# Set-up of the first image: order of the loads, three load semaphores, group norm first, another place for the staged feed-forward matrix

### What does this kernel compute?

```python
x = x + conv_block(group_norm(x))      # 1x1 convolutions, 2x2 convolutions, state-space scans over
                                       # three resolutions in two directions, gate, 1x1 convolution out
t = to_tokens(x)
t = t + attention(layer_norm(t))       # 8 heads, softmax(q k^T / 8) v, projection
t = t + feed_forward(layer_norm(t))    # haar transform, interpolate 256 -> 512, fc1, gelu, fc2, inverse haar
x = from_tokens(t)

# group_norm, 32 groups of 16 channels
m, s = mean(g), var(g)
v = (g - m) / sqrt(s + 1e-5)
# conv block, the head of it
xz = conv1x1(v, in_w, in_b);  x, z = split(xz);  f1 = conv1x1(x, c1_w, c1_b)
```

### What does the change do?

The first image is loaded first, then what the convolution fold needs (counted on `conv_in`), then what the feed-forward fold needs (on `hidden_in`), then the other 14 (on `weights_in`). `S_FC1` moves to words 30720 to 38911. VectorE does the group norm of the first image ahead of everything but four memsets; TensorE's two group-mean products come after the convolution fold. The bias product with `proj` moves behind the feed-forward fold, into another PSUM bank. The loop isn't touched.

```diff
@@ -291,7 +291,7 @@
         S_INW = region(0, [DT, C])
         S_C1 = region(1024, [DT, D])
         S_U = region(1536, [CT, D])
-        S_FC1 = region(2560, [CT, HID])
+        S_FC1 = region(30720, [CT, HID])
         S_SEL = region(10752, [N_STATE, P])
         S_NEG = region(14848, [P])
         S_PROJ = region(15104, [CT, C])
@@ -306,6 +306,8 @@
 
 
         weights_in = sem("weights_in")
+        conv_in = sem("conv_in")
+        hidden_in = sem("hidden_in")
         consts_set = sem("consts_set")
         setup_pe = sem("setup_pe")
         setup_act = sem("setup_act")
@@ -463,41 +465,43 @@
 
 
         SETUP_DVE, SETUP_ACT, SETUP_PE, CONSTS = 4, 9, 10, 18
-        W_ALL = 16 * 20
+        W_ALL = 16 * 14
 
 
         with nc.Block() as block:
             @block.sync
             def _(sp):
+                load_ahead(sp, gn_first, t["x"][0])
+                for dst, src in [(gmat[:], t["gmat"]), (S_INW, t["in_x"]), (S_C1, t["c1"]), (vecs[:], t["vecs"])]:
+                    sp.dma_start(dst, src).then_inc(conv_in, 16)
+                for dst, src in [(S_U, t["up"]), (S_FC1, t["fc1"])]:
+                    sp.dma_start(dst, src).then_inc(hidden_in, 16)
                 for dst, src in [
-                    (S_INW, t["in_x"]), (S_C1, t["c1"]), (S_U, t["up"]), (S_FC1, t["fc1"]), (vecs[:], t["vecs"]), (ident[:], t["ident"]),
-                    (gmat[:], t["gmat"]), (S_SEL[0:96], t["sel"]), (S_NEG, t["neg"]), (mask4[:], t["mask4"]),
-                    (wz[:], t["in_z"]), (wout[:], t["out"]), (wqkv[:], t["qkv"]), (S_PROJ, t["proj"]),
-                    (xw[1][:], t["xw1"]), (xw[2][:], t["xw2"]), (xw[3][:], t["xw3"]),
-                    (dtw[1][DT_ROW:DT_ROW + R_DT, :], t["dtw1"]), (dtw[2][DT_ROW:DT_ROW + R_DT, :], t["dtw2"]),
-                    (dtw[3][DT_ROW:DT_ROW + R_DT, :], t["dtw3"]),
+                    (ident[:], t["ident"]), (S_PROJ, t["proj"]), (S_SEL[0:96], t["sel"]), (S_NEG, t["neg"]), (mask4[:], t["mask4"]),
+                    (wz[:], t["in_z"]), (xw[1][:], t["xw1"]), (dtw[1][DT_ROW:DT_ROW + R_DT, :], t["dtw1"]),
+                    (xw[2][:], t["xw2"]), (dtw[2][DT_ROW:DT_ROW + R_DT, :], t["dtw2"]),
+                    (xw[3][:], t["xw3"]), (dtw[3][DT_ROW:DT_ROW + R_DT, :], t["dtw3"]), (wout[:], t["out"]), (wqkv[:], t["qkv"]),
                 ]:
                     sp.dma_start(dst, src).then_inc(weights_in, 16)
-                load_ahead(sp, gn_first, t["x"][0])
                 sp.wait_ge(setup_dve, SETUP_DVE)
                 sp.wait_ge(setup_act, SETUP_ACT)
-                sp.wait_ge(setup_pe, SETUP_PE)
+                sp.wait_ge(setup_pe, SETUP_PE + 1)
             @block.tensor
             def _(pe):
 
-                pe.wait_ge(weights_in, W_ALL)
+                pe.wait_ge(conv_in, 64)
                 for ct in range(CT):
                     for m in range(DT):
                         mm = pe.matmul(ps[:, ct, 0:D], S_INW[:, m, P * ct:P * ct + P], S_C1[:, m, :], start=m == 0, stop=m == DT - 1)
                 mm.then_inc(setup_pe, 1)
                 for o in range(DT):
                     for m in range(DT):
-                        pe.matmul(ps[:, 4, o:o + 1], S_C1[:, m, P * o:P * o + P], vec("in_bx", m), start=m == 0, stop=m == DT - 1)
-                for o in range(CT):
-                    for m in range(CT):
-                        mm = pe.matmul(ps[:, 4, 2 + o:3 + o], S_PROJ[:, m, P * o:P * o + P], vec("v_b", m), start=m == 0, stop=m == CT - 1)
+                        mm = pe.matmul(ps[:, 4, o:o + 1], S_C1[:, m, P * o:P * o + P], vec("in_bx", m), start=m == 0, stop=m == DT - 1)
                 mm.then_inc(setup_pe, 1)
-                pe.wait_ge(setup_dve, 1 + 1)
+                for k in range(2):
+                    group_means(pe, gn_first, k, 5)
+                pe.wait_ge(setup_dve, 2)
+                pe.wait_ge(hidden_in, 32)
                 for j in range(DT):
                     for h in range(4):
                         if j == 1 and h == 0:
@@ -506,24 +510,26 @@
                             mm = pe.matmul(ps[:, h, :], S_U[:, ct, P * j:P * j + P], S_FC1[:, ct, BANK * h:BANK * h + BANK],
                                            start=ct == 0, stop=ct == CT - 1)
                         mm.then_inc(setup_pe, 1)
+                pe.wait_ge(weights_in, W_ALL)
+                for o in range(CT):
+                    for m in range(CT):
+                        mm = pe.matmul(ps[:, 7, o:o + 1], S_PROJ[:, m, P * o:P * o + P], vec("v_b", m), start=m == 0, stop=m == CT - 1)
+                mm.then_inc(setup_pe, 1)
                 pe.wait_ge(consts_set, CONSTS)
-                for k in range(2):
-                    group_means(pe, gn_first, k, 5)
 
             @block.scalar
             def _(act):
                 nc.scalar.preload_act_table_set(EXP_AND_LN)
-                act.wait_ge(weights_in, W_ALL)
-                act.wait_ge(consts_set, CONSTS)
+                group_std(act, gn_first, 5)
                 for h in range(4):
                     act.wait_ge(setup_pe, 3 + h)
                     nc.scalar.activation(w1[:, 0, BANK * h:BANK * h + BANK], ps[:, h, :], ACT.Copy).then_inc(setup_act, 1)
                 for h in range(4):
                     act.wait_ge(setup_pe, 7 + h)
                     nc.scalar.activation(w1[:, 1, BANK * h:BANK * h + BANK], ps[:, h, :], ACT.Copy).then_inc(setup_act, 1)
+                act.wait_ge(conv_in, 64)
                 a, n = VEC["Al1"][0], 96
                 nc.scalar.activation(vecs[:, a:a + n], vecs[:, a:a + n], ACT.Exp).then_inc(setup_act, 1)
-                group_std(act, gn_first, 5)
 
             @block.vector
             def _(dve):
@@ -531,6 +537,12 @@
                 nc.vector.memset(ones_c[:], 1.0 / C).then_inc(consts_set, 1)
                 nc.vector.memset(ones_d[:], 1.0 / D).then_inc(consts_set, 1)
                 nc.vector.memset(cm_other[:], -1.0 / D).then_inc(consts_set, 1)
+                group_norm(dve, gn_first, 5)
+                dve.wait_ge(setup_pe, 1)
+                nc.vector.tensor_copy(wf[:], ps[:, 0:4, 0:D]).then_inc(setup_dve, 1)
+                dve.wait_ge(setup_pe, 2)
+                a = VEC["c1_b"][0]
+                nc.vector.tensor_tensor(f1_b[:], ps[:, 4, 0:2], vecs[:, a:a + 2], ALU.add).then_inc(setup_dve, 1)
                 dve.wait_ge(weights_in, W_ALL)
                 dve.wait_ge(consts_set, 3)
                 nc.vector.tensor_tensor(cm_same[:], ident[:], ones_d[:], ALU.subtract).then_inc(consts_set, 1)
@@ -548,19 +560,13 @@
                 nc.vector.tensor_copy(sel[:], S_SEL[0:96]).then_inc(consts_set, 1)
                 nc.vector.tensor_copy(neg[:], S_NEG).then_inc(consts_set, 1)
                 nc.vector.memset(maxima[:], 0.0).then_inc(consts_set, 1)
-                dve.wait_ge(setup_pe, 1)
-                nc.vector.tensor_copy(wf[:], ps[:, 0:4, 0:D]).then_inc(setup_dve, 1)
-                dve.wait_ge(setup_pe, 2)
-                a = VEC["c1_b"][0]
-                nc.vector.tensor_tensor(f1_b[:], ps[:, 4, 0:2], vecs[:, a:a + 2], ALU.add).then_inc(setup_dve, 1)
+                dve.wait_ge(setup_pe, SETUP_PE + 1)
                 a = VEC["proj_b"][0]
-                nc.vector.tensor_tensor(o_b[:], ps[:, 4, 2:6], vecs[:, a:a + 4], ALU.add).then_inc(setup_dve, 1)
+                nc.vector.tensor_tensor(o_b[:], ps[:, 7, 0:4], vecs[:, a:a + 4], ALU.add).then_inc(setup_dve, 1)
                 dve.wait_ge(setup_act, SETUP_ACT)
                 a = VEC["Al1"][0]
                 nc.vector.tensor_scalar(vecs[:, a:a + 96], vecs[:, a:a + 96], -1.0, None, ALU.mult).then_inc(setup_dve, 1)
                 dve.wait_ge(setup_dve, SETUP_DVE)
-                dve.wait_ge(setup_pe, SETUP_PE)
-                group_norm(dve, gn_first, 5)
                 dve.wait_ge(*gn_first["dve"](20))
```

### What does the profiler show before the change?

How to read it: one execution, slowest core, us unless ns; L and a number is a source line. 1 busy time by engine, 2 the same in 40 slices (tenths; PEclk the granted TensorE clock), 3 DMA queues, 4 the chain that set the end, 5 groups by cost and what they waited for, 6 DMA issues and landing times. The chain is left out here.

```text
span 6379.0 us, 51312 instructions
## 1 busy us (share of the span) xinstructions
PE 5589.8 (88%) x17632; PEld 2508.9 (39%) x17632; DVE 4374.9 (69%) x5690; ACT 2516.8 (39%) x3268; POOL 3076.5 (48%) x1460
## 2 busy tenths in 40 slices
PE   6879988799888998789987899878998789987899
PEld 3343443434434344343433434334343344433434
DVE  3985649866497665966559675596656967479574
ACT  2533335333353333534335333453334534244332
POOL 1863518534285442844438353383534825258352
PEclk9999999999999999999999999999999999999999
DMA  3420024100241002410024100240003400034001
GB/s 130 145 77 0 1 87 145 70 1 21 77 144 60 0 27 82 144 50 0 27 90 145 40 1 27 100 148 27 1 27 110 152 14 1 27 123 142 10 1 40
DMA packets 101754, 401.01 MB, mean 63 GB/s; under 512 B 11464, under 2 KB 12512, under 8 KB 96864
## 3 DMA queue, kind: packets, MB, share of 16 engines
q1 hardware_dynamic: 101440, 397.20, 17.5%
HBM read 379.16 MB, written 17.99 MB: 62 GB/s over the span
## 5 line engine op out<-in xcount | busy, mean ns | idle before, releaser
L1608 POOL TENSOR_TENSOR arena<-arena 128x1024 f32<-128x1024 f32 x512 | 1206.0, 2360 | 1538.6 <-DVE arena L1337 1379.0
L1636 POOL TENSOR_TENSOR arena<-arena 128x1024 f32<-128x1024 f32 x448 | 1079.7, 2410 | 1483.4 <-ACT arena L1264 1430.6
L1337 DVE TENSOR_TENSOR_SCAN arena<-arena,ps 128x512 f32<-128x512 f32 x1024 | 1268.6, 1239 | 0.2
L692 PE MATMUL ps<-arena,ident 128*128 128x512 f32 x2048 | 988.5, 602 | 18.3 <-POOL arena L1608 18.3
L1077 ACT ACTIVATE arena<-arena,vecs 128x1024 f32<-128x1024 f32 x512 | 587.3, 1147 | 639.6 <-DVE arena L1337 636.5
L1264 ACT ACTIVATE arena<-ps 128x1024 f32<-128x1024 f32 x512 | 519.7, 1025 | 665.7 <-PE ps L877 647.7
L1480 DVE TENSOR_REDUCE maxima<-ps 128x1 f32<-128x1024 f32 x512 | 607.6, 1221 | 241.9 <-PE ps L854 237.3
L1317 DVE TENSOR_TENSOR ps<-arena,ps 128x512 f32<-128x512 f32 x1024 | 689.4, 674 | 33.3 <-PE ps L667 29.3
L667 PE MATMUL ps<-scans,sel 96*128 96x512 bf16 x1024 | 377.6, 399 | 364.9 <-DVE arena L1337 338.8
L875 PE MATMUL ps<-qk_parts 128*128 128x512 f32 x2048 | 621.1, 425 | 24.8 <-DVE arena L1493 14.8
L887 PE MATMUL ps<-arena 128*64 128x512 f32 x2048 | 522.3, 611 | 0.0
(11 more groups left out here) (162 smaller groups left out, 7363.1 us busy)
## 6 DMA issues: line engine op xcount, KB each, us to landing
arena<-c_rows SPq DMA_DIRECT2D x552, 512.0 KB, 3.6
arena<-in_x SPq DMA_DIRECT2D x34, 1024.0 KB, 8.8
arena<-in_fc SPq DMA_DIRECT2D x8, 2048.0 KB, 13.4
out<-arena SPq DMA_DIRECT2D x32, 512.0 KB, 2.8
arena<-in_proj SPq DMA_DIRECT2D x9, 1024.0 KB, 4.8
scans<-in_c SPq DMA_DIRECT2D x8, 1024.0 KB, 5.5
arena<-in_c SPq DMA_DIRECT2D x8, 1024.0 KB, 8.6
arena<-in_fc SPq DMA_DIRECT2D x1, 4096.0 KB
```

What stands on the lines that cost most here:

```text
L692: mm = pe.matmul(out, ident[:], HC[:, u % 3, BANK * k:BANK * k + BANK], start=False, stop=n == N_STATE - 1)
L1337: ins = nc.vector.tensor_tensor_scan(h[:, cs][:, w], DECAY[:, u % 2, cs][:, w], ring(t)[:, w], start, ALU.mult, ALU.add)
L1608: ins = nc.gpsimd.tensor_tensor(HC[:, u % 3, :], H[:, u % 3, :], CB[:, j % 3, :], ALU.mult)
L1636: nc.gpsimd.tensor_tensor(sums, PR[:, 0, :] if kt == 1 else sums, PR[:, i % 4, :], ALU.add).then_inc(den_pool.sem, 1)
```

### What were the times without the change?

| | before |
|---|---|
| median of 3 runs | 6375.31 us |
| lowest and highest | 6374.62 and 6388.23 us |
| the profiled execution's own time | 6380.64 us |
| its span | 6379.0 us |
| mean granted TensorE clock | 0.969 |
| busy share PE, DVE, ACT, POOL | 88%, 69%, 39%, 48% |
| first load issued | 0.75 us |
| first matrix product of the set-up | 37.35 us |
| first matrix product of the loop | 93.47 us |

### Faster or slower?

The edit saved 0.58% of the run time.

| | before | changed |
|---|---|---|
| median, runs beside the changed kernel | 6386.67 us (5 runs, 6374.62 to 6388.23) | 6345.26 us (5 runs, 6343.34 to 6348.39) |
| median, second series on one chip | 6374.99 us (20 runs, 6369.40 to 6383.07) | 6345.99 us (4 runs, 6343.25 to 6355.51) |
| span of the profiled execution | 6379.0 us | 6346.7 us |
| first matrix product of the set-up | 37.35 us | 12.78 us |
| first product of the feed-forward fold | 49.97 us | 26.32 us |

The changed kernel is faster by half a per cent: the ratio is 0.9942, 95% interval 0.9927 to 0.9956. The second series gives 0.9952, 0.9935 to 0.9969.

The account below looks back on a forecast made before the run. The set-up was taken as one serial chain that nothing else overlaps; its steps summed to a loop start at 61.5 instead of 93.5 us, 32 us earlier, and 6375.3 - 32.5 = 6343 us, between 6335 and 6352.

Parts of the forecast that it names:

- One wait for 20 loads held TensorE for 37.35 us: Set-up start: all engines wait 37.35 us for the last of 20 loads; the other 14 loads would cost nothing.
- The group norm off the tail: Set-up end: group norm runs alone from 81.15 to 92.78 us; moved forward, it takes some 5 us, to 23.5.
- The times of landing: Set-up loads at some 370 GB/s: image near 8 us, convolution weights near 10.5, feed-forward matrices near 23.
- the stretch from the convolution weights to the fold: Set-up from 10.5 to about 25 us: convolution fold 6.3, first bias product 1, group norm some 5, `wf` and `f1_b` 1.4.
- The feed-forward fold: Set-up on TensorE: starts at about 25 us, takes 30.1 us with its gap, to 55.1.
- The moved bias product: Set-up behind the feed-forward fold: adds at most 5.41 us, to 60.5.
- A TensorE that enters the loop at the full clock: Loop entry: this or a faster bias product may add 1 to 3 us to the gain.
- The way to the other side: Loop: clock lower by half a per cent after a denser start costs about 28 us, giving 6371 us; slower had chance 0.01.

### Why was the prediction right?

The main cause: the set-up was a serial chain that nothing else of the launch overlapped, and its end moved from 93.5 to 61.9 us, by 31.6 us, while the loop, whose code is the same, took 6285.5 us before and 6284.8 after. That these agree to 0.7 us is luck: a second profile of the changed kernel has 6291.6. With the feed-forward fold done twice, so that the loop started 26.9 us later, the median rose by 26.9 us. The forecast was 6343 us, between 6335 and 6352; the time was 6345.3, a ratio of 0.9942 (0.9927 to 0.9956), and 0.9952 in a second series.

- **One wait for 20 loads held TensorE for 37.35 us: right, and the larger part.** With the loads in the new order, the three semaphores and the moved bias product, but the group norm put back to the end, the kernel took 6354.5 us against 6375.0 before: 20.5 of the 29.0 us that the full change brought in the same series. Some 1.8 us of this are the bias product's (below). The order of the loads and the separate waits were not tried one without the other. With the whole change except that TensorE's first product again waits for all 20 loads, it took 6373.8, and nothing was left of the gain. The total of bytes and the end of the transfers didn't matter, since the last load now lands at 41.4 us while TensorE works until 61. The Trainium skill, "DMA: Bandwidth & Descriptors", section "Two DMAs through the same engine are not ordered", says that the completion semaphore is the ordering an author has, not the place in the queue. The trace shows each wait ending by its own count, VectorE's for the image at 10.39 us, TensorE's for the convolution weights at 12.77 and VectorE's for the rest at 41.40; no run here shows a load that landed out of turn.
- **The group norm off the tail: right.** It ran alone for 11.6 us at the end. Moved to the front it delays the feed-forward fold by 2.4 us, which starts at 26.32 us where its matrices alone would let it start at 23.95, and the fold then ran 0.8 us longer, more of it at the low clock. The net is 8.5 us, and with only the norm put back to the end the kernel took 8.5 us more (6354.5 against 6346.0). It needs the first point for its full worth: two small matrix products of the norm stand behind the convolution fold on TensorE, and with one wait for all loads VectorE idled 33.6 us for them. The norm's part on the path was then 5.3 us, and the image, now ahead of the weights in the queue, made TensorE start 4.5 us later (41.8 us against 37.35); the loop started only 2.2 us earlier than before. What the prediction didn't ask is what the 2.4 us are spent on: VectorE copies `wf` behind the norm, at 24.99 us, though it idles 4.44 us for the group means while the convolution fold ends. With the norm at the end that copy stood at 18.71 us, so by these rows a copy ahead of the wait for the group means would give back about 2.4 us (an estimate, not run).
- **The times of landing were forecast 2.3 us too early, of which 1.3 us reached the feed-forward fold.** The image was to land near 8 us and the convolution weights near 10.5, by the mean rate of 370 GB/s; they were there at 10.39 and 12.77. The rate between 3 and 7 us was 264 GB/s where it had been 381 with the old order, and by 10.39 us 2.7 MB had moved (257 GB/s on average), 0.6 MB more than the image, so later loads took a share. The feed-forward fold started at 26.3 us instead of the forecast 25; the other 1.0 us came back because the stretch from the convolution weights to the fold took 13.5 us where the forecast had 14.5. Its own terms for this stretch, 6.3, 1, 5 and 1.4 us, add up to 13.7 only, so most of what came back is a sum rounded up and not a faster step.
- **The feed-forward fold: 31.1 us, forecast 30.1.** The first half took 16.43 us instead of 15.41, as more of it ran at the low clock: the granted clock was 0.50 from its start at 26.3 until 31 us, and in the kernel before from 50.0 until about 52.8.
- **The moved bias product: 3.63 us, forecast at most 5.41.** Right behind dense products it ran at a granted clock of 1.00, where the clock had fallen to 0.50 within it in the kernel before. This and the two points above nearly cancel, 1.3 and 1.0 us later and 1.8 us earlier, so that the loop started at 61.9 us where the sum said 61.5; this closeness is luck.
- **A TensorE that enters the loop at the full clock (part of the 1 to 3 us allowed for) didn't come.** The loop's first 32 products took 15.67 us against 15.83 before. The granted clock fell to 0.50 as the loop began (below).
- **The way to the other side, a loop that runs at a lower clock after a denser start, was not taken.** The mean granted clock was 0.969 to 0.972 over the nine runs of the changed kernel and 0.968 to 0.974 over twenty of the kernel before. Where it was 0.971 or 0.972, the spans were 6341.6 to 6346.7 us (7 runs) against 6370.7 to 6375.3 (11 runs), about 30 us apart in the middle. With the feed-forward fold done twice, 30 us more of dense work, the loop took 6286.8 us.

What is not settled: identical code had a median of 6386.7 us in one series and 6375.0 in another, and loops of 6284.8 and 6291.6 us in two profiles. In the second series the scatter of the kernel before goes with the mean granted clock: the three runs at 0.968 or 0.969 had spans of 6379.2 to 6381.4 us, the two at 0.973 or 0.974 6367.8 and 6368.6. What makes the clock differ from run to run is open. The scatter is why the gain reads 41 us by one pair of medians and 29 by the other, around the 32 that the traces show.

### What carries over to other kernels?

A one-time set-up ahead of a loop is paid in full, so count it in microseconds and not in shares: 32 us were 0.5% here, with no instruction of the loop touched. Split a wait for "all weights" by first use, and order the queue by the same list; do this first, since work moved ahead stops half-way while an engine that it needs for one small product stands at the big wait, and its data, loaded first, then delay the weights. A staging buffer that overlaps a result forces an order too, so look in whose place it can lie at that time.

### What did the runs show of the hardware?

**The order of the loads changed the early rate.** The busy times of two stretches of the kernel before (the columns are the stretch and its length; busy time and count of PE, PEld, DVE, ACT and POOL; granted clock; share of the transfer engines, GB/s):

```profile
3.00:7.00 4.00, 0.00 (x0) 0.00 (x0) 0.00 (x0) 0.00 (x0) 0.00 (x0) 1.00 1.03 381
7.00:11.00 4.00, 0.00 (x0) 0.00 (x0) 0.00 (x0) 0.00 (x0) 0.00 (x0) 1.00 1.03 439
```

The same stretches of the changed kernel:

```profile
3.00:7.00 4.00, 0.00 (x0) 0.00 (x0) 0.00 (x0) 0.00 (x0) 0.00 (x0) 1.00 0.98 264
7.00:11.00 4.00, 0.00 (x0) 0.00 (x0) 0.61 (x1) 0.00 (x0) 0.00 (x0) 1.00 1.03 410
```

With the two halves of the image at the head of the queue the stretch from 3 to 7 us moved 264 GB/s with the 16 engines 98% busy; with weight matrices there, 381. The four other runs with the image first show 246 to 269 GB/s at 89 to 91%. From 7 to 11 us the two are near each other, 410 and 439. The packets were smaller with the image first: from 1 to 11 us 979 of them moved 2.91 MB, against 502 for 3.60 MB. Whether this or another property of the image's transfers slows them was not tried.

**TensorE's clock fell again between two busy stretches.** The changed kernel from the moved bias product to the loop's first products, in the same columns:

```profile
57.00:61.00 4.00, 3.91 (x34) 3.58 (x32) 0.06 (x1) 0.77 (x2) 0.00 (x0) 1.00 0.00 0
61.00:65.00 4.00, 3.12 (x4) 1.43 (x5) 0.22 (x2) 1.28 (x1) 0.00 (x0) 0.62 0.57 172
65.00:69.00 4.00, 4.00 (x10) 1.74 (x9) 0.00 (x0) 0.69 (x1) 0.00 (x0) 0.95 0.84 352
```

The loop's entry in the kernel before:

```profile
81.00:93.00 12.00, 2.00 (x8) 1.86 (x8) 8.93 (x21) 0.38 (x2) 0.00 (x0) 0.61 0.00 0
93.00:97.00 4.00, 3.53 (x4) 1.51 (x5) 0.00 (x0) 1.28 (x1) 0.00 (x0) 0.50 0.59 207
97.00:101.00 4.00, 4.00 (x11) 1.83 (x10) 0.00 (x0) 0.69 (x1) 0.00 (x0) 0.97 0.76 317
```

The convolution fold, both bias products and the first microseconds of the feed-forward fold in the kernel before:

```profile
37.00:43.00 6.00, 5.65 (x14) 4.55 (x15) 3.57 (x14) 0.00 (x0) 0.00 (x0) 1.00 0.49 196
43.00:50.00 7.00, 6.75 (x45) 6.59 (x43) 1.45 (x3) 0.00 (x0) 0.00 (x0) 0.72 0.00 0
50.00:55.00 5.00, 5.00 (x9) 2.26 (x10) 0.00 (x0) 0.00 (x0) 0.00 (x0) 0.71 0.00 0
```

A granted clock of 1.00 is 2.4 GHz and 0.50 is 1.2 GHz. In the changed kernel TensorE was busy with weight loads and one-column products until 60.9 us, at 1.00, and idle for 1.0 us; the clock then was 0.50 from 62 to 65 us, and the stretch from 61 to 65 holds 4 products where the following one holds 10. The kernel before shows that no idle time is needed for this: there TensorE was busy without a gap from 44 to 49 us with the 32 one-column products of the bias, and the granted clock went from 1.00 to 0.50 at 46 us in the midst of them; the feed-forward fold behind them began at 0.50. Whether in the changed kernel the idle microsecond had a part in it as well wasn't told apart.

In these profiles the granted clock column can't be taken at its word ahead of the first change that it shows. From 37 to 43 us of the kernel before it reads 1.00, but until 42 us the weight loads of the convolution fold took 0.34 us each, as they do in the feed-forward fold at 0.50, and from 42.6 us on 0.19, as they do at 1.00. The Trainium skill, "TensorE: Matmul & The Clock Gate", section "Part 1: The HAM clock gate", says that the low level is the default and that activity lifts it. The lengths of these weight loads agree, the column's 1.00 during the first 37 idle microseconds doesn't; at the loop's entry the column agrees too, from 0.50 at 62 to 65 us to 1.00 at 66 to 70 in the changed kernel.
